# GpSimd splits the expert weights: a constant factor in tensor-scalar instructions, the loop written out

## Chip, cores and metric

The kernel runs on one core of one Trainium2 chip. The metric is the device time of one execution in microseconds (us). The kernel before took 873.93, 878.08 and 880.64 us in three runs; the median is 878.08 us. The profiled execution, from which all rows below are taken, took 876.1 us.

## What is computed

Four layers, each an attention over a short context followed by a feed-forward block, on `x` of 4 batches of 512 tokens with 128 features. Each adds its result to `x`:

```python
x = x + _L0_xattn_ref(_layernorm(x), ctx_1024, ...)   # 16 heads, 32 keys
x = x + _L0_ffn_ref(_layernorm(x), ...)               # experts: 8, two chosen
x = x + _L1_xattn_ref(_layernorm(x), ctx_1024, mask, ...)
x = x + _L1_ffn_ref(_layernorm(x), ...)               # experts: 8 and a shared one
x = x + _L2_xattn_ref(_layernorm(x), ctx_1024, ...)
x = x + _L2_ffn_ref(_layernorm(x), ...)               # layer norm, gelu, layer norm
x = x + _L3_xattn_ref(_layernorm(x), ctx_1024, ...)
x = x + _L3_ffn_ref(_layernorm(x), ...)               # experts: 12, three chosen
```

The expert weights of layers 0, 1 and 3 are f32 in memory. The kernel multiplies them by 64 and holds each as a sum of two f16 numbers, a high and a low part, so that TensorE can multiply in f16 with three products in place of one f32 product. This change concerns the making of these two parts.

## The kernel before, in words

Each engine has an instruction stream of its own, written out by hand, and semaphores order them. The eight stages follow each other as a0, f0, a1, f1, a2, f2, a3, f3 (attention and feed-forward of layers 0 to 3), each over the four batches. Stages a0, a2 and a3 run the same function `heads`. In every stage VectorE (DVE) does the softmax reductions, the layer norm of the batch to come (`ln_step`, lines 1343 to 1364: many instructions on 128x4 numbers and a few on 128x128) and the sums into `X`; line 1465 ends a batch of `heads`, line 1579 a batch of f0.

The weights come in 56 pieces of 128x384 numbers. SyncE (SP) loads a piece into one of two buffers `raw` (line 372), and first waits until GpSimd (POOL) has counted the piece that lay there as used (`raw_used`, line 364). Behind the sixth piece SP issues a few other loads (lines 366 to 371), behind the last one the filling of a table in memory with zeros (lines 376 and 377). POOL takes the pieces in order in a loop of 28 rounds of two. For each piece it waits for the load (line 478), multiplies by 64 into `scaled` in f32 (line 479), multiplies by 64 into the high part in f16 (line 480), drains (line 481: the next instruction waits until the earlier ones have written), and takes the difference of the two as the low part (line 482). The factor is a second tensor operand: `scale64`, one number per partition, read again for each element. Ahead of the loop POOL makes small constants (lines 448 to 458) and block matrices of the keys (`keys_apart`, line 464); behind it, keys of layer 2 (line 464 again), and then its part of f1 (line 497).

TensorE waits for 6 pieces ahead of f0, for 24 ahead of f1 and for all 56 ahead of f3 (lines 1057, 1121, 1194); DVE waits for all 56 ahead of a3 (line 1662).

Of the kernel before, what the change touches and what calls it, by code (L numbers as in the profile page):

```python
# [23 lines left out]
ALU = mybir.AluOpType  # L24
# [3 lines left out]
P = 128  # L28
# [12 lines left out]
WSCALE = 64.0  # L41
# [12 lines left out]
PIECE = 384  # L54
PIECES = W_COLS // PIECE
# [61 lines left out]
def bcast(ap, axis, count):  # L117

    shape = list(ap.shape)
    shape.insert(axis, count)  # L120
    return ap.unsqueeze(axis).to_broadcast(shape)


def build(nc, x, ctx, attw, cols, rows, biases, router, moe_w, mlp_w, bdown, mask1, mask2, consts, out):
    stack = ExitStack()
    with stack:
        def sb(name, shape, dt=F32):
            return stack.enter_context(nc.sbuf_tensor(name, shape, dt))
# [16 lines left out]
        raw = [raws[:, i, :] for i in range(2)]  # L145
        scaleds = sb("scaleds", [P, 2, PIECE])
        scaled = [scaleds[:, i, :] for i in range(2)]
        scale64 = sb("scale64", [P, 1])
        WHL = sb("WHL", [P, W_COLS // P, 2, P], F16)
# [194 lines left out]
        def place(e):  # L344

            return (0, AT_LAST) if e == S1 - 1 else (e % 2, 0)
# [3 lines left out]
        def _(sp):  # L350
# [31 lines left out]
            def load_rows(n):  # L382

                h, g = divmod(n, GROUPS)
                if g == 0:
                    sp.wait_ge(sent[h], 16 * HTILES * TOP3)
                if n >= RING:
                    sp.wait_ge(s["xs_mm"], n - RING + 1)
                    sp.wait_ge(s["dest"], n - RING + 1)
                for j in range(g * GROUP, min(JOBS, (g + 1) * GROUP)):  # L390
                    e = fixed_expert(j)
                    if e is not None:
                        at = slice(e * SLOTS, e * SLOTS + P)
                    else:
                        if j == FIRST_OPEN:
                            sp.wait_ge(s["map"], h + 1)
                        m = PLACES * h + job_place(j)
                        _, ats = nc.values_load_multi_w_load_instructions(
                            job_row[0:1, m:m + 1], engines=(mybir.EngineType.SP,), min_val=0, max_val=ROWS3 - P,
                            skip_runtime_bounds_check_because="made from counts that add up to the rows of the table")  # L400
                        at = bass.ds(ats[0], P)
                    sp.dma_start(xsort[:, n % RING, j % GROUP, :], xs_d[h][at, :]).then_inc(xs_ld[n % RING], 16)
# [43 lines left out]
        @block.gpsimd  # L446
        def _(pool):
            nc.gpsimd.memset(ones[:, :], 1.0).then_inc(pre["const"], 1)
            nc.gpsimd.memset(ones16[:, :], 1.0).then_inc(pre["const"], 1)
            nc.gpsimd.memset(onesb[:, :], 1.0).then_inc(pre["const"], 1)  # L450
            pool.wait_ge(ld["const"], 16)
            nc.gpsimd.tensor_copy(tri16[:, :], kc[:, K_TRI:K_TRI + P]).then_inc(pre["const"], 1)
            nc.gpsimd.memset(before[:, 0, :], 0.0).then_inc(pre["const"], 1)
            nc.gpsimd.memset(scale64[:, :], WSCALE).then_inc(pre["const"], 1)
            nc.gpsimd.memset(zeros[:, :], 0.0).then_inc(pre["const"], 1)
            nc.gpsimd.memset(bd[:, :], 0.0).then_inc(pre["const"], 1)
            nc.gpsimd.tensor_copy(ident16[:, :], ident).then_inc(pre["const"], 1)
            nc.gpsimd.iota(spare[:, :], [[P, FILLS]], base=PLANES, channel_multiplier=1).then_inc(pre["const"], 1)
            pool.wait_ge(pre["const"], 10)

            def keys_apart(l):
                pool.wait_ge(pre["kT"], l + 1)
                for b in range(BATCHES):
                    ins = nc.gpsimd.tensor_tensor(kbd[l][:, b, :, :], bcast(kT[:, l, b, :], 1, HEADS),
                                                  bcast(headm, 2, KEYS), ALU.mult)
                ins.then_inc(pre["kbd"], 1)

            keys_apart(0)
            keys_apart(3)

            def cut(n, at):
                here = bass.ds((2 * at + n) * (PIECE // P), PIECE // P)
                factor = scale64[:, :].to_broadcast([P, PIECE])

                def parts(a):
                    return a.rearrange("p (c n) -> p c n", n=P)

                pool.wait_ge(ld_w[n], 16 * (at + 1))
                nc.gpsimd.tensor_tensor(scaled[n], raw[n], factor, ALU.mult)
                nc.gpsimd.tensor_tensor(WHL[:, here, 0, :], parts(raw[n]), parts(factor), ALU.mult)  # L480
                pool.drain()  # L481
                nc.gpsimd.tensor_tensor(WHL[:, here, 1, :], parts(scaled[n]), WHL[:, here, 0, :], ALU.subtract)\  # L482
                    .then_inc(w["raw_used"], 1)

            with pool.Fori(0, PIECES // 2) as i:
                cut(0, i)
                cut(1, i)
            pool.wait_ge(A[0]["x"], BATCHES)
            keys_apart(2)

            s = F[1]
            with pool.Fori(0, BATCHES) as b:
                for e in range(S1):
                    j, at = place(e)
                    for c in range(2):
                        pool.wait_ge(s["hh"], 2 * (S1 * b + e) + c + 1)
                        nc.gpsimd.tensor_tensor(hl[:, j, at + c, :], big[:, j, at + c, :], hh[:, j, at + c, :],  # L497
                                                ALU.subtract).then_inc(s["split"], 1)

            s = F[3]  # L500
            pool.wait_ge(ld["zero"], 32 * HALVES)

            def send_rows(b):
                h = b // HALF
                pool.wait_ge(ld["rows3"], 16 * TOP3 * (b + 1))
                pool.wait_ge(s["slot"], b + 1)
                for t in range(TILES):
                    for k in range(TOP3):
                        at = bass.IndirectOffsetOnAxis(ap=slot3[:, TILES * b + t, k:k + 1], axis=0)
                        pool.indirect_dma_start(xs_d[h], at, thrice[b % 2][:, t, k, :], None).then_inc(sent[h], 16)  # L510

            def send_result(i):
                h, j = divmod(i, JOBS)
                n = GROUPS * h + j // GROUP
                pool.wait_ge(s["y"], i + 1)
                if j % GROUP == 0:
                    pool.wait_ge(s["dest"], n + 1)
                pool.indirect_dma_start(yp_d[h], bass.IndirectOffsetOnAxis(ap=dest3[:, n, j % GROUP:j % GROUP + 1], axis=0),  # L518
                                        y_out[:, n % STORES, j % GROUP, :], None).then_inc(y_sent[n % STORES], 16)

            def tags(b):

                for t in range(TILES):
                    ins = nc.gpsimd.iota(thrice[b][:, t, :, 2 * P:ROW].bitcast(I32).rearrange("p k d -> p (k d)"),  # L524
                                         [[SLOTS, TOP3]], base=P * (TILES * b + t), channel_multiplier=1)
                ins.then_inc(s["tags"], 1)

            pool.wait_ge(M["x"], BATCHES)
            tags(0)
            pool.wait_ge(s["tags"], 1)  # L530
            send_rows(0)
            pool.wait_ge(A[3]["x"], BATCHES + ROUND0[3])
            tags(1)
            pool.wait_ge(s["tags"], 2)
            send_rows(1)
            for i in range(HALVES * JOBS):
                if i == 13:
                    send_rows(2)
                if i == 18:
                    send_rows(3)  # L540
                send_result(i)
# [1650 lines left out]
```

## Time and profile before

| | |
|---|---|
| median of three runs | 878.08 us (873.93 to 880.64) |
| profiled execution | 876.1 us, of which 874.3 us is the span from first to last instruction |
| busy in the span: TensorE, DVE, ACT, POOL | 665.2, 674.2, 342.6, 361.0 us |
| POOL's three instructions of a piece (lines 479, 480, 482) | 47.7 + 46.2 + 55.1 us, 56 of each |

A row of a group of instructions says: line, engine, operation, output and inputs, shapes, count, then busy us and mean ns of one, then the engine's idle time just before these instructions and what ended it. A row of the timeline says: start, duration, engine, line, operation, and in brackets the idle time before it.

### The profile page before, as it was taken

The numbers are of one execution on the slowest core, as the hardware profiler recorded it, in microseconds if no ns is written. First come the engines' busy times: TensorE is split into PE (matmuls) and PEld (weight loads), VectorE is DVE, ScalarE is ACT, GpSimd is POOL, SyncE is SP. The second block draws the span as 40 slices with busy tenths as digits, with TensorE's granted clock in tenths as the row PEclk, the third lists the DMA queues.
The fourth block names the chain that finished last, engine by engine and source line by source line (L and its number), as shares of the span: only waits on it lengthen the run. The fifth ranks groups of instructions, "written<-read, shape, count | busy, mean of one in ns | idle before, by whom it ended". The sixth has DMA issues, their size and how long they took to land.

```text
span 874.3 us, 16093 instructions
## 1 busy us (share of the span) xinstructions
PE 665.2 (76%) x4781; PEld 427.4 (49%) x4781; DVE 674.2 (77%) x2214; ACT 342.6 (39%) x594; POOL 361.0 (41%) x392
## 2 busy tenths in 40 slices
PE   4298764658789888888879977998981198969990
PEld 3165531223455545555446623546661077757870
DVE  6989899999878797979987746857885078836694
ACT  1143232112234646464434422546440166636550
POOL 2979998970005454444410000000006435776551
PEclk9688777789669999999979955969995599979996
DMA  4232222289999970000000000000002233232414
GB/s 144 59 87 72 73 63 73 64 146 156 59 98 157 75 1 0 0 0 1 1 1 0 1 0 1 0 1 1 0 28 84 64 97 100 62 101 81 131 48 123
DMA packets 97469, 49.28 MB, mean 56 GB/s; under 512 B 34571, under 2 KB 94883, under 8 KB 97412
## 3 DMA queue, kind: packets, MB, share of 16 engines
q1 hardware_dynamic: 93636, 40.81, 32.2%
q0 software_dynamic: 3776, 7.77, 2.7%
q8 instruction: 30, 0.49, 0.3%
q14 instruction: 27, 0.22, 0.1%
HBM read 22.33 MB, written 23.07 MB: 52 GB/s over the span
## 4 chain that ended last, share of the span: by engine, by line
PE 32%; issue 28%; POOL 19%; POOLq 8%; DVE 7%; ACT 3%; DMA 2%; SPq 1%; DVEq 0%; ACTq 0%
POOLq L481 7%; POOL hl L497 7%; POOL WHL L480 5%; POOL xs_d L510 4%; PE pb L1247 3%; PE pb L1187 3%; PE pb L885 3%; PE pb L904 2%; POOL WHL L482 2%; PE pb L1170 2%; PE pb L1265 2%; PE pb L895 2%; PE pb L815 2%; PE pb L816 2%; PE pb L817 2%
## 5 line engine op out<-in xcount | busy, mean ns | idle before, releaser
L497 POOL TENSOR_TENSOR hl<-big,hh 128x512 f16<-128x512 f32 x72 | 83.4, 1179 | 165.6 <-ACT hh L694 165.6
L815 PE MATMUL pb<-WHL,hh 128*128 128x128 f16 (+2 forms) x352 | 80.6, 262 | 34.9 <-POOL hl L497 20.5
L518 POOL DMA_INDIRECT yp_d<-kbd,dest x70 | 70.8, 1012 | 65.8 <-DVE kbd L1987 57.6
L1978 DVE TENSOR_TENSOR hl<-big,hl 128x512 f16<-128x512 f32 x70 | 48.7, 696 | 52.3 <-ACT hl L738 51.0
L816 PE MATMUL pb<-WHL,hl 128*128 128x128 f16 (+2 forms) x352 | 79.8, 260 | 0.0
L817 PE MATMUL pb<-WHL,hh 128*128 128x128 f16 (+2 forms) x352 | 79.3, 259 | 0.0
L815 PE MATMUL pb<-xhl,WHL 128*128 (+1 forms) x152 | 60.3, 397 | 20.2 <-DVE xhl L1544 17.6
L694 ACT ACTIVATE hh<-big 128x512 f16<-128x512 f32 x72 | 44.3, 630 | 58.6 <-DVE big L1919 58.6
L524 POOL IOTA xhl<- 128x3 int32 x4 | 0.4, 126 | 159.4 <-DVE X L2070 159.4
L815 PEld LDWEIGHTS pb<-WHL,hh 128*128 128x128 f16 x352 | 35.5, 101 | 61.4 <-issue 19.4
L482 POOL TENSOR_TENSOR WHL<-scaleds,WHL 128x384 f32 x56 | 55.1, 985 | 13.1 <-issue 13.1
L816 PE MATMUL pb<-xhl,WHL 128*128 (+1 forms) x152 | 60.1, 396 | 0.0
L1919 DVE SCALAR_TENSOR_TENSOR big<-pb,big 128x512 f32<-128x512 f32 x72 | 46.5, 684 | 17.5 <-ACT big L691 14.5
L817 PE MATMUL pb<-xhl,WHL 128*128 (+1 forms) x152 | 59.9, 394 | 0.0
L583 ACT ACTIVATE big<-big 128x512 f32<-128x512 f32 x48 | 30.2, 630 | 74.6 <-DVE big L1408 74.6
L733 ACT ACTIVATE big<-pb 128x512 f32<-128x512 f32 x70 | 41.5, 596 | 41.7 <-PE pb L817 41.4
L1187 PE MATMUL pb<-WHL,hl 128*128 (+1 forms) x280 | 54.9, 276 | 2.1 <-DVE kbd L1987 2.0
L1364 DVE TENSOR_SCALAR xn<-X,mean_x,rstd_x 128x128 f32<-128x128 f32 (+1 forms) x128 | 54.7, 468 | 1.0
L885 PE MATMUL pb<-kbd,att 128*128 128x512 f32 (+1 forms) x96 | 54.9, 659 | 0.7
L815 PE MATMUL pb<-hl,WHL 128*128 128x128 f16 x280 | 52.5, 224 | 0.0
L817 PE MATMUL pb<-hl,WHL 128*128 128x128 f16 x280 | 52.4, 223 | 0.0
L816 PE MATMUL pb<-hl,WHL 128*128 128x128 f16 x280 | 52.4, 223 | 0.0
(275 smaller groups left out, 1902.0 us busy)
## 6 DMA issues: line engine op xcount, KB each, us to landing
xs_d<-zeros SPq DMA_DIRECT2D x2, 6912.0 KB, 64.5
raws<-moe_w SPq DMA_DIRECT2D x56, 192.0 KB, 2.4
hh<-xs_d SPq DMA_DIRECT2D x70, 64.5 KB
xhl<-big SPq DMA_DIRECT2D x6, 256.0 KB
att<-big SPq DMA_DIRECT2D x6, 256.0 KB
kbd<-yp_d SPq DMA_DIRECT2D x6, 256.0 KB, 3.6
big<-yp_d SPq DMA_DIRECT2D x6, 256.0 KB
yp_d<-kbd,dest POOLq DMA_INDIRECT x70
```

What stands on the lines that cost most here:

```text
L481: pool.drain()
L482: nc.gpsimd.tensor_tensor(WHL[:, here, 1, :], parts(scaled[n]), WHL[:, here, 0, :], ALU.subtract)\
L497: nc.gpsimd.tensor_tensor(hl[:, j, at + c, :], big[:, j, at + c, :], hh[:, j, at + c, :], ALU.subtract).then_inc(s["split"], 1)
L518: pool.indirect_dma_start(yp_d[h], bass.IndirectOffsetOnAxis(ap=dest3[:, n, j % GROUP:j % GROUP + 1], axis=0), y_out[:, n % STORES, j % GR ...
L815: mm(dst, sh, mh, start=start, stop=False)
L816: mm(dst, sl, mh, start=False, stop=False)
L817: return mm(dst, sh, ml, start=False, stop=stop)
L885: ins = mm(pb[t % 2][:, :], qT[:, t * P:(t + 1) * P], kbd[l][:, b, :, :].rearrange("p h k -> p (h k)"), start=True, stop=l != 2)
L1187: mm(bank[:, 0:2 * P], h_hi[i % 2][:, tok], wflat[:, bass.ds(here, 2 * P)], start=c == 0, stop=False, skip_group_check=True)
L1364: ins = ts_(dst(t), src(t), mean[:, t:t + 1], rstd[:, t:t + 1], ALU.subtract, ALU.mult)
L1919: stt(big[:, j, at + c, :], pb[2 + c][:, :], 1.0 / WSCALE, big[:, j, at + c, :], ALU.mult, ALU.mult).then_inc(s["prod"], 1)
L1978: tt(h_lo[i % 2], h_full[i % 2], h_hi[i % 2], ALU.subtract).then_inc(s["split"], 1)
```

## The change

```diff
             def cut(n, at):
-                here = bass.ds((2 * at + n) * (PIECE // P), PIECE // P)
-                factor = scale64[:, :].to_broadcast([P, PIECE])
+                here = slice((2 * at + n) * (PIECE // P), (2 * at + n + 1) * (PIECE // P))
 
                 def parts(a):
                     return a.rearrange("p (c n) -> p c n", n=P)
 
                 pool.wait_ge(ld_w[n], 16 * (at + 1))
-                nc.gpsimd.tensor_tensor(scaled[n], raw[n], factor, ALU.mult)
-                nc.gpsimd.tensor_tensor(WHL[:, here, 0, :], parts(raw[n]), parts(factor), ALU.mult)
+                nc.gpsimd.tensor_scalar(WHL[:, here, 0, :], parts(raw[n]), WSCALE, None, ALU.mult)
+                nc.gpsimd.tensor_scalar(scaled[n], raw[n], WSCALE, None, ALU.mult)
                 pool.drain()
                 nc.gpsimd.tensor_tensor(WHL[:, here, 1, :], parts(scaled[n]), WHL[:, here, 0, :], ALU.subtract)\
                     .then_inc(w["raw_used"], 1)
 
-            with pool.Fori(0, PIECES // 2) as i:
+            for i in range(PIECES // 2):
                 cut(0, i)
                 cut(1, i)
```

The two multiplications take the factor as a constant in the instruction, and the high part is made first. The loop is unrolled when the program is built, so the place in `WHL` is a fixed address instead of one worked out in registers. The drain, the subtraction, the buffers and the waits stay, and so do the streams of the other engines.

Below is POOL's stream in the loop of before, from the first multiplication of one round to the branch back. `raws` holds the two buffers, `scaleds` the f32 products, `WHL` the parts; ISA and REGISTER_ALU rows are work on registers.

```order
L479 TENSOR_TENSOR scaleds<-raws,scale 128x384 [waits ld_w0]
L480 ISA
L480 TENSOR_TENSOR WHL<-raws,scale 128x3x128
L482 ISA
L482 TENSOR_TENSOR WHL<-scaleds,WHL 128x3x128
L479 TENSOR_TENSOR scaleds<-raws,scale 128x384 [waits ld_w1]
L480 ISA
L480 TENSOR_TENSOR WHL<-raws,scale 128x3x128
L482 ISA
L482 TENSOR_TENSOR WHL<-scaleds,WHL 128x3x128
L485 REGISTER_ALU
L485 COMPARE_AND_BRANCH
```

The same two pieces in the changed kernel, here the last two of the 56, and what follows them (the line numbers from 474 on are one lower):

```order
L478 TENSOR_SCALAR WHL<-raws 128x3x128 [waits ld_w0]
L479 TENSOR_SCALAR scaleds<-raws 128x384
L481 TENSOR_TENSOR WHL<-scaleds,WHL 128x3x128
L478 TENSOR_SCALAR WHL<-raws 128x3x128 [waits ld_w1]
L479 TENSOR_SCALAR scaleds<-raws 128x384
L481 TENSOR_TENSOR WHL<-scaleds,WHL 128x3x128
L464 TENSOR_TENSOR kbd<-kT,kc 128x512 [waits pre_kT,heads_x]
```

The register work and the branch are gone, two of three instructions have one tensor input in place of two, and the order of the three is another. Nothing else stands elsewhere.

## Rows read from the trace of the kernel before

**Rows 1.** Busy time: stretch, length, PE, PEld, DVE, ACT, POOL, granted clock, DMA, GB/s.

```profile
25.70:188.30 162.60, 104.53 (x481) 62.03 (x482) 151.10 (x402) 43.69 (x68) 144.71 (x170) 0.75 0.29 78
192.40:260.00 67.60, 50.26 (x217) 29.29 (x216) 58.98 (x279) 17.54 (x28) 0.00 (x0) 0.76 1.39 106
```

**Rows 2.** Groups of instructions, POOL, 0 to 190 us.

```profile
L482 POOL TENSOR_TENSOR WHL<-scaleds,WHL 128x384 f32 x56 | 55.1, 985 | 13.1 <-issue 13.1
L479 POOL TENSOR_TENSOR scaleds<-raws,scale 128x384 f32<-128x384 f32 x56 | 47.7, 852 | 4.8 <-DMA raws<-moe_w 4.8
L480 POOL TENSOR_TENSOR WHL<-raws,scale 128x384 f32 x56 | 46.2, 825 | 0.0
L464 POOL TENSOR_TENSOR kbd<-kT,kc 128x512 f32<-128x512 f32 x10 | 10.3, 1059 | 9.2 <-ACT kT L552 9.2
L455 POOL MEMSET zeros<- 128x256 f16 x1 | 0.3, 305 | 0.0
...
L457 POOL CAST ident<-kc 128x128 f16<-128x128 f32 x1 | 0.3, 280 | 0.0
...
L448 POOL MEMSET ones<- 128x128 f32 x1 | 0.2, 204 | 0.3 <-POOLq L2184 0.3
```

**Rows 3.** Groups of instructions, DVE, 26 to 188 us (POOL splits weights).

```profile
L1880 DVE SCALAR_TENSOR_TENSOR att<-pb,cw,att 128x128 f32<-128x128 f32 x56 | 19.1, 342 | 0.2
...
L1359 DVE TENSOR_TENSOR tmp_x<-tmp_x,var_x 128x4 f32<-128x4 f32 x20 | 10.2, 512 | 0.3
```

**Rows 4.** Groups of instructions, DVE, 193 to 260 us (POOL idle).

```profile
L1880 DVE SCALAR_TENSOR_TENSOR att<-pb,cw,att 128x128 f32<-128x128 f32 x56 | 19.6, 349 | 0.8
...
L1359 DVE TENSOR_TENSOR tmp_x<-tmp_x,var_x 128x4 f32<-128x4 f32 x14 | 2.2, 157 | 0.2
```

**Rows 5.** Timeline, DVE, near 66 us.

```profile
65.61 0.74 DVE L1359 TENSOR_TENSOR tmp_x<-tmp_x,var_x 128x4 f32<-128x4 f32 x1
66.39 0.75 DVE L1361 SCALAR_TENSOR_TENSOR rstd_x<-tmp_x,rstd_x 128x4 f32<-128x4 f32 x1
```

**Rows 6.** Timeline, POOL, the same stretch and on to the next piece.

```profile
65.42 0.92 POOL L482 TENSOR_TENSOR WHL<-scaleds,WHL 128x384 f32 x1 [0.24 <-issue]
66.29 0.83 POOL L479 TENSOR_TENSOR scaleds<-raws,scale 128x384 f32<-128x384 f32 x1
67.08 0.83 POOL L480 TENSOR_TENSOR WHL<-raws,scale 128x384 f32 x1
68.13 0.91 POOL L482 TENSOR_TENSOR WHL<-scaleds,WHL 128x384 f32 x1 [0.23 <-issue]
```

**Rows 7.** Timeline, DVE, adds that end batches of a0, f0 and a3.

```profile
58.01 0.69 DVE L1465 TENSOR_TENSOR X<-pb,X 128x512 f32 x1 [1.67 <-PE pb L918]
...
77.01 0.69 DVE L1465 TENSOR_TENSOR X<-pb,X 128x512 f32 x1 [1.67 <-PE pb L918]
...
155.57 0.69 DVE L1579 TENSOR_TENSOR X<-att,X 128x512 f32 x1 [0.43 <-issue]
...
186.78 0.78 DVE L1579 TENSOR_TENSOR X<-att,X 128x512 f32 x1 [0.18 <-issue]
...
209.37 0.69 DVE L1579 TENSOR_TENSOR X<-att,X 128x512 f32<-128x512 f32 x1
...
616.88 0.69 DVE L1465 TENSOR_TENSOR X<-pb,X 128x512 f32 x1 [0.67 <-PE pb L918]
...
629.74 0.69 DVE L1465 TENSOR_TENSOR X<-pb,X 128x512 f32 x1 [0.67 <-PE pb L918]
```

**Rows 8.** Timeline, POOL, from the end of the split to f1.

```profile
188.29 4.06 POOL L464 TENSOR_TENSOR kbd<-kT,kc 128x512 f32<-128x512 f32 x4
262.85 2.27 POOL L497 TENSOR_TENSOR hl<-big,hh 128x512 f16<-128x512 f32 x2 [70.50 <-ACT hh L694]
```

**Rows 9.** The page's DMA issues: output and input, queue, count, size, us to landing.

```profile
raws<-moe_w SPq DMA_DIRECT2D x56, 192.0 KB, 2.4
```

**Rows 10.** Timeline, PE, the first product of f1.

```profile
257.85 0.61 PE L815 MATMUL pb<-xhl,WHL 128*128 128x512 f16 x1
```

**Rows 11.** The page's chain that ended last, by line.

```profile
POOLq L481 7%; POOL hl L497 7%; POOL WHL L480 5%; POOL xs_d L510 4%; PE pb L1247 3%; PE pb L1187 3%; PE pb L885 3%; PE pb L904 2%; POOL WHL L482 2%; PE pb L1170 2%; PE pb L1265 2%; PE pb L895 2%; PE pb L815 2%; PE pb L816 2%; PE pb L817 2%
```

## The prediction, made before the changed kernel ran

> **What bounds the kernel now.** I read the chain of waits first, and it misleads here: it gives POOL's drain at L481 7% of the span and L480 and L482 some per cent more [rows 11]. But nobody waits for these weights when they are made. POOL's last piece is done by 188.3 us, its own next stage starts only at 262.85 us after 70.5 us of idle time [rows 8], and TensorE uses the first f1 weights, which need 24 of the 56 pieces, at 257.85 us [rows 10]. The chain runs through POOL because it steps back along that engine where it finds no releaser.
>
> The busy time by stretch, read second, shows who bounds that time: from 25.7 to 188.3 us DVE is busy 151.10 of 162.60 us (93%), TensorE 104.53, ACT 43.69, POOL 144.71 [rows 1]. So POOL can matter only through DVE, and the groups of DVE's instructions, read third, show that it does. The 128x4 product at L1359 takes 512 ns on average while POOL splits weights and 157 ns while POOL is idle; L1880, with one input in PSUM, takes 342 and 349 [rows 3, 4]. The timelines of both engines side by side show how: L1359 starts at 65.61 and ends at 66.35, when POOL's L482 ends (66.34); L1361 starts at 66.39 and ends at 67.14, when POOL's L479 ends (67.12) [rows 5, 6]. A DVE instruction with two SBUF inputs waits until the POOL instruction in progress is over.
>
> What this costs is seen where equal work runs with and without POOL. A batch of a0 takes 77.01 - 58.01 = 19.00 us, the same batch of a3 takes 629.74 - 616.88 = 12.86; a batch of f0 takes 186.78 - 155.57 = 31.21 us, the next, nearly all with POOL idle, 209.37 - 186.78 = 22.59 [rows 7]. That is 32% and 28% of the time. I take 30%: of the 162.6 us of the split, about 48.8 us are lost.
>
> **The change, part by part.** *The two multiplications.* They took 0.83 us each, L482 0.92 [rows 6]. The trace has no tensor-scalar on POOL. The nearest row is the one operation with one tensor input, the cast at L457: 280 ns for 128 numbers per partition. From there to 384 numbers I need a slope. Instructions without an input (the memsets of 128 and of 256 numbers) grow by (305 - 204) / 128 = 0.79 ns per number, instructions with two inputs (L480 with 384, L464 with 512) by (1059 - 825) / 128 = 1.83 [rows 2]. So the bounds are 280 + 256 x 0.79 = 482 and 280 + 256 x 1.83 = 748 ns; the middle, one input lying between none and two, is 0.62 us. Taking the three rows less kindly, it could be as slow as today's 0.83, or slower, since no row shows the operation; that is a rival.
>
> *The register work.* Between the end of L480 and L482 lie 0.24 us [rows 6], drain and address together. The drain stays; the address goes. Bounds are 0 and 0.24 us; I take 0.15 for what stays, near the upper one because the drain waits for the same writes. *The branch* and the registers at a round's start lie beside L482 and show no idle time; removing them is free. *The longer stream* (280 rows in place of 126) has to be fetched; POOL is not waited for, so a pause of a microsecond or two there costs nothing, and while POOL pauses DVE gains. *The order* of the two multiplications changes nothing: the drain waits for both.
>
> *The period of a piece.* Starts lie 0.04 us closer than the durations say (66.29 + 0.83 against 67.08) [rows 6]. A piece now takes 68.13 - 65.42 = 2.71 us; with multiplications of t it takes 0.87 + (t - 0.04) + t + 0.15 = 0.98 + 2t, so 2.22 us for t = 0.62. But a buffer is loaded again only after it is counted as used, and the load takes 2.4 us [rows 9], with the signals about 2.45. With two buffers, two pieces take the longer of 2 x 2.22 and 2.22 + 2.45 = 4.67 us. Today it is 5.42, just over 2.71 + 2.45 = 5.16. So of the 0.98 us that POOL saves in two pieces, 0.23 turn into waits for loads. The split then lasts 28 x 4.67 + 10.8 = 141.6 us, where 10.8 is what it has today beyond 56 x 2.71: waits for loads (4.8 [rows 2]) and stretched instructions. It ends near 167 us instead of 188.3, and the zero fill behind it starts some 20 us earlier; nothing waits for that.
>
> *What DVE gets back.* A DVE instruction that comes while a POOL instruction of length d runs waits half of d on average, so the loss per unit of DVE's own progress goes with the sum of the squares of d over the period. Now: 2 x 0.83^2 + 0.92^2 = 2.22 us^2 in 162.6 / 56 = 2.90 us, or 0.767. After: 2 x 0.62^2 + 0.92^2 = 1.62 in 141.6 / 56 = 2.53, or 0.638. Loss against progress is 0.30 / 0.70 = 0.429 now, and 0.429 x 0.638 / 0.767 = 0.357 after, which is 26.3% of the time. 26.3% of 141.6 us is 37.2 us, where 48.8 were lost. **Saved: 11.6 us.** If the whole 0.24 us gap stayed, it would be half a microsecond less. The saving stands at the end, since behind 188 us DVE is still busy 58.98 of 67.60 us [rows 1] and starts each next stage that much sooner; from f1 on nothing changes.
>
> The sum is made against the profiled execution, 876.1 us: 876.1 - 11.6 = 864.5 us. That execution lies 2.0 us under the median of 878.1.
>
> **The same sum for other lengths t.** The lower bound 0.48 gives 2 x 0.48 + 0.98 = 1.94 and 4.39 for two pieces, 133.7 us of split, 23.4% or 31.4 us lost: 17.4 saved, 858.7 us. The upper bound 0.75 gives 149.7 us and 43.7 lost: 5.1 saved, 871 us. These are the forecast's own range, 859 to 871.
>
> **A page weighed against the rows.** By the rows, two inputs cost 1.83 ns per number and the price of one input is open between 0.79 and 1.83. The Trainium skill, GPSIMD Engine Reference, sections 2.1 and 3.1, says that two inputs time-multiplex one read port, at about 2.5 cycles per number, while a body of at most two operations is bound by the port at 1.03 cycles; at its 1.2 GHz I estimate 2.1 and 0.86 ns. The rows' 1.83 is below the first. By the page's second figure t would be near the lower bound, and the sum near the first rival's; no run here shows it yet. The Trainium skill, SBUF — State Buffer, section "Who interferes with whom", says that a DVE instruction with two SBUF inputs contends with any POOL instruction that reads SBUF, the second to issue blocking until the first is over; that agrees with L1359's 512 against 157 ns, and it speaks against hoping that one-input instructions would leave DVE alone.
>
> **The rivals.** *First, cheaper:* one input costs what no input costs, 204 + 256 x 0.79 = 0.41 us. Two pieces take 4.25 us, the split 129.8 us, and 22.2% or 28.8 us are lost: 20.0 saved, 856 us. The memset's slope speaks for it, the cast's 280 ns against the memset's 204 for as many numbers against. Should one-input instructions not block DVE at all, 0.92^2 alone would remain in the sum and the time would be near 850; no row here shows a POOL instruction that reads SBUF and lets DVE pass, so this gets little of the chance.
>
> *Second, no change:* a tensor-scalar costs what the tensor-tensor costs, t = 0.83. The factor at L480 is one number per partition, and if POOL's loop is bound by its arithmetic rather than by its reads, dropping that input frees nothing. Two pieces take 5.28 us, and 0.4 us are saved: 876 us. For it speaks that f16 or f32 output makes little difference (852 and 825 ns [rows 2]); against it that the cast, scaled, is under 0.75.
>
> *Third, slower:* the tensor-scalar takes longer than the tensor-tensor. The place is L478 and L479; the break-even is t = 0.83, and from about t = 0.97 on the kernel is over 1% slower. At t = 1.06, what POOL needs today for 512 numbers with two inputs (L464), the split lasts 184.4 us, 63.5 us are lost and the time is 891 us. For it speaks that this operation has two steps and a constant to be read out of the instruction, and no row prices them; against it the cast.
>
> **How the numbers follow.** About 1% (9 us) is what a measurement of this kernel can tell from no change. The forecast (t from 0.48 to 0.75, 859 to 871 us) has 50%; the first rival, with the still cheaper cases, 14%; t from 0.75 to 0.95 (871 to 885 us), the second rival among them, 18%; the third rival beyond that 18%. A gain of over 1% against the median means below 869.3 us: t below about 0.71, 44 of the forecast's 50 and the 14, so 58%. Slower by over 1% is the third rival, 18%. The rest, 24%, is within 1%. The range of 8 in 10 leaves out most of the third rival and the rarest cheap cases: 851 to 886 us.
>
> **What would show it.** Right: the two tensor-scalar groups at 0.5 to 0.75 us each; POOL's last low part near 167 us; idle time of POOL before each second piece, ended by the load of raws; L1359 clearly under 512 ns while POOL splits and still above 157; a0's batch near 18 us and f0's second near 29. Wrong: a tensor-scalar group at 0.83 us or more, or a0 and f0 as long as before although POOL is done sooner. In that case DVE's waits were not what held these stages, and the 30% is the step that fails.

## The result and the profile after

The changed kernel took 853.44 us (median of four runs, 846.12 to 855.34) against 876.93 us for the kernel before in the same comparison. The ratio is 0.9715, 95% interval 0.9645 to 0.9784: 2.9% faster. The prediction was 864.5 us, so the direction was right, but the gain of 23.5 us is twice the 11.6 us forecast. The profiled execution took 855.34 us, with a span of 852.3 us.

POOL's groups of instructions (0 to 260 us; columns as in [rows 2]) show the price of the new instructions:

```profile
L479 POOL TENSOR_SCALAR scaleds<-raws 128x384 f32<-128x384 f32 x56 | 68.6, 1225 | 0.0
L478 POOL TENSOR_SCALAR WHL<-raws 128x384 f16<-128x384 f32 x56 | 67.2, 1201 | 4.0 <-DMA raws<-moe_w 4.0
L481 POOL TENSOR_TENSOR WHL<-scaleds,WHL 128x384 f16<-128x384 f32 x56 | 53.0, 946 | 8.9 <-issue 1.1
```

The tensor-scalar is not cheaper than the tensor-tensor: 1.20 and 1.23 us where [rows 2] have 0.83 and 0.85. By itself that is the third rival's case, and POOL's split ends later than before, not sooner (POOL's timeline: the key products that follow the split at once, and the first instruction of f1):

```profile
223.96 4.06 POOL L464 TENSOR_TENSOR kbd<-kT,kc 128x512 f32<-128x512 f32 x4
239.76 1.16 POOL L496 TENSOR_TENSOR hl<-big,hh 128x512 f16<-128x512 f32 x1 [11.74 <-ACT hh L693]
```

In [rows 8] the split ended at 188.3 us and f1's first POOL instruction began at 262.85 us. So POOL works 36 us longer, and f1 still begins 23.1 us sooner: the whole gain is made ahead of f1. DVE's groups while POOL splits (26 to 224 us) answer to [rows 3]:

```profile
L1879 DVE SCALAR_TENSOR_TENSOR att<-pb,cw,att 128x128 f32<-128x128 f32 x112 | 38.8, 346 | 1.1
...
L1358 DVE TENSOR_TENSOR tmp_x<-tmp_x,var_x 128x4 f32<-128x4 f32 x35 | 9.0, 257 | 0.6
```

The 128x4 product takes 257 ns where it took 512, though POOL's instructions are longer; 157 ns is its time with POOL idle [rows 4]. How that can be is seen in the timelines of DVE and of POOL side by side:

```profile
57.67 0.77 DVE L1360 SCALAR_TENSOR_TENSOR rstd_x<-tmp_x,rstd_x 128x4 f32<-128x4 f32 x1
58.47 0.43 DVE L1356 SCALAR_TENSOR_TENSOR tmp_x<-rstd_x 128x4 f32<-128x4 f32 x1
58.94 0.16 DVE L1358 TENSOR_TENSOR tmp_x<-tmp_x,var_x 128x4 f32<-128x4 f32 x1
...
59.67 0.37 DVE L1360 SCALAR_TENSOR_TENSOR rstd_x<-tmp_x,rstd_x 128x4 f32<-128x4 f32 x1
```

```profile
57.48 0.94 POOL L481 TENSOR_TENSOR WHL<-scaleds,WHL 128x384 f16<-128x384 f32 x1
58.39 1.16 POOL L478 TENSOR_SCALAR WHL<-raws 128x384 f16<-128x384 f32 x1
59.52 1.16 POOL L479 TENSOR_SCALAR scaleds<-raws 128x384 f32<-128x384 f32 x1
```

The first DVE instruction comes during the tensor-tensor and ends with it (58.44 against 58.42), as in [rows 5, 6]. The second comes 0.08 us into the tensor-scalar L478 and ends at 58.90, 0.51 us after that one's start and 0.65 us ahead of its end. The third comes later in the same tensor-scalar and takes its free 0.16 us. The fourth ends at 60.04, again 0.52 us after the start of L479. So a tensor-scalar holds DVE for its first part alone. The rest of this trace agrees: where L1358 or L1360 began in the first 0.25 us of a tensor-scalar that ran unhindered, it ended 0.51 to 0.52 us after that one's start, and where one began more than 0.33 us into it, it was not held.

The batches (DVE's adds, to compare with [rows 7]: a0's first two, then f0's first three):

```profile
51.58 0.69 DVE L1464 TENSOR_TENSOR X<-pb,X 128x512 f32 x1 [0.65 <-PE pb L917]
...
64.85 0.69 DVE L1464 TENSOR_TENSOR X<-pb,X 128x512 f32 x1 [0.59 <-PE pb L917]
...
126.07 0.89 DVE L1578 TENSOR_TENSOR X<-att,X 128x512 f32 x1 [0.43 <-issue]
...
149.35 0.69 DVE L1578 TENSOR_TENSOR X<-att,X 128x512 f32 x1 [0.18 <-issue]
...
172.34 1.18 DVE L1578 TENSOR_TENSOR X<-att,X 128x512 f32<-128x512 f32 x1
```

a0's batch takes 13.3 us in place of 19.0, f0's first 23.3 in place of 31.2. The third f0 add comes 37.0 us sooner than in [rows 7], yet f1 begins only 23.1 us sooner. Some of the gain is given back in between, in the rest of f0 and in a1, where POOL now still splits. Busy time by stretch for a1, first in the kernel before (POOL idle), then in the changed one (length, then PE, PEld, DVE, ACT, POOL):

```profile
225.90:263.00 37.10, 30.45 (x115) 19.71 (x116) 30.15 (x148) 12.57 (x22) 0.15 (x1) 0.59 1.55 68
```

```profile
192.30:240.00 47.70, 33.28 (x115) 21.86 (x116) 41.54 (x148) 12.55 (x22) 34.49 (x34) 0.53 0.64 116
```

DVE's same 148 instructions take 41.5 us in place of 30.2, and the stage 47.7 in place of 37.1. Taken one by one from f0's last add to f1, they lose 12.5 us: 5.6 where they met a tensor-scalar, 4.6 where they met the subtraction and 2.3 at the key products behind the split. So the tensor-scalars are cheaper for DVE, but not free.

### The profile page after: what moved, and what is told of

Same layout as the page of the kernel before. It is cut to its first block, busy times and chain, and to the rows that moved or that the text cites. A ratio compares the mean times of both kernels' runs of the same rounds, so it can differ in the third digit from the quotient of the medians.

```text
span 852.3 us, 15896 instructions
## 1 busy us (share of the span) xinstructions
PE 662.8 (78%) x4781; PEld 425.7 (50%) x4781; DVE 651.1 (76%) x2214; ACT 342.3 (40%) x594; POOL 407.4 (48%) x392
## 4 chain that ended last, share of the span: by engine, by line
PE 32%; POOL 27%; issue 20%; POOLq 8%; DVE 7%; ACT 3%; DMA 2%; SPq 1%; DVEq 0%; ACTq 0%
POOL scaleds L479 8%; POOLq L480 8%; POOL hl L496 7%; POOL WHL L481 6%; POOL xs_d L509 4%; PE pb L1246 3%; PE pb L884 3%; PE pb L1186 3%; PE pb L903 3%; PE pb L1169 2%; PE pb L1264 2%; PE pb L894 2%; PE pb L815 2%; PE pb L814 2%; PE pb L816 2%
## 5 line engine op out<-in xcount | busy, mean ns | idle before, releaser
L517 POOL DMA_INDIRECT yp_d<-kbd,dest x70 | 75.9, 1085 | 60.7 <-DVE kbd L1986 49.1
L478 POOL TENSOR_SCALAR WHL<-raws 128x384 f16<-128x384 f32 x56 | 67.2, 1201 | 4.0 <-DMA raws<-moe_w 4.0
L479 POOL TENSOR_SCALAR scaleds<-raws 128x384 f32<-128x384 f32 x56 | 68.6, 1225 | 0.0
L732 ACT ACTIVATE big<-pb 128x512 f32<-128x512 f32 x70 | 41.5, 596 | 41.4 <-PE pb L816 41.1
L481 POOL TENSOR_TENSOR WHL<-scaleds,WHL 128x384 f16<-128x384 f32 x56 | 53.0, 946 | 8.9 <-issue 1.1
L509 POOL DMA_INDIRECT xs_d<-xhl,slot x24 | 24.6, 1024 | 65.0 <-DVE slot L1729 58.0
L1363 DVE TENSOR_SCALAR xn<-X,mean_x,rstd_x 128x128 f32<-128x128 f32 (+1 forms) x128 | 52.7, 466 | 1.0
```

Source lines behind the costliest of these rows:

```text
L478: nc.gpsimd.tensor_scalar(WHL[:, here, 0, :], parts(raw[n]), WSCALE, None, ALU.mult)
L479: nc.gpsimd.tensor_scalar(scaled[n], raw[n], WSCALE, None, ALU.mult)
```

## The experiments

The theory after these rows: while POOL reads SBUF, a DVE instruction with two SBUF inputs waits. A POOL instruction with two inputs reads to its end; one with one input is done with reading early and works on. Longest waits, from the timelines: 0.36 us for the tensor-scalar (0.52 less DVE's own 0.16), 0.69 and 0.77 us for the two kinds of tensor-tensor. The comparisons below share later runs of the kernel before (medians 875.5 to 876.8 us). An edit is shown against the changed kernel, and line numbers are those of each run's own kernel.

**The written-out loop alone.**

```diff
-                nc.gpsimd.tensor_scalar(WHL[:, here, 0, :], parts(raw[n]), WSCALE, None, ALU.mult)
-                nc.gpsimd.tensor_scalar(scaled[n], raw[n], WSCALE, None, ALU.mult)
+                factor = scale64[:, :].to_broadcast([P, PIECE])
+                nc.gpsimd.tensor_tensor(scaled[n], raw[n], factor, ALU.mult)
+                nc.gpsimd.tensor_tensor(WHL[:, here, 0, :], parts(raw[n]), parts(factor), ALU.mult)
```

> The loop over the pieces is written out as in the changed kernel, but both multiplications are the tensor-tensor instructions of before. Theory (the kind of instruction does it: a tensor-tensor keeps a DVE instruction with two SBUF inputs waiting to its end, a tensor-scalar only for about its first half microsecond): the multiplications take 0.83 us as before, a piece about 2.65 us, the split ends near 185 us, L1359 stays above 450 ns while POOL splits, the batches of a0 stay at 19 us, and the time is that of before within 1% (868 to 880 us). Rival (the written-out loop, without registers and branch, does it): the time is that of the changed kernel, 846 to 856 us, with batches of a0 near 13.3 us.

Measured: 875.49 us against 875.52, ratio 1.001 (0.9979 to 1.004). The two adds below (DVE's timeline) make an a0 batch of 19.5 us:

```profile
59.34 0.69 DVE L1466 TENSOR_TENSOR X<-pb,X 128x512 f32 x1 [2.22 <-PE pb L919]
...
78.86 0.69 DVE L1466 TENSOR_TENSOR X<-pb,X 128x512 f32 x1 [1.45 <-PE pb L919]
```

The loop, its registers and its branch are worth nothing; the kind of the two multiplications makes the gain.

**One tensor-scalar of two.**

```diff
-                nc.gpsimd.tensor_scalar(scaled[n], raw[n], WSCALE, None, ALU.mult)
+                factor = scale64[:, :].to_broadcast([P, PIECE])
+                nc.gpsimd.tensor_tensor(scaled[n], raw[n], factor, ALU.mult)
```

> As the changed kernel, but the f32 product is again a tensor-tensor; only the high part is a tensor-scalar. Theory (a tensor-scalar blocks for a longest wait of 0.36 us, a tensor-tensor of 0.83 us for 0.69, one of 0.92 us for 0.77; the loss goes with the sum of their squares over the period): 0.36^2 + 0.69^2 + 0.77^2 = 1.20 us^2 in a piece of about 3.0 us, between 1.55 in 2.9 for before and 0.85 in 3.5 for the changed kernel: about half of the gain, 860 to 870 us, a0's batch 15 to 17.5 us. Rival (it is the length of the POOL instructions that DVE waits for, whatever their kind): 1.20, 0.83 and 0.92 us give more loss than before, 880 us or more.

Measured: 858.84 us, ratio 0.9812 (0.9782 to 0.9842), so 17 us of gain, a little more than the range expected; a0's batch took 14.2 us (51.79 to 65.97), below the 15 to 17.5 expected. More than half of the gain comes from one of the two instructions, since with the shorter tensor-tensor the split ends at 205 us and a1 loses less (40.2 us from f0's last add to f1, against 48.2 in the changed kernel). The rival, by which DVE waits for the whole length of a POOL instruction whatever its kind, is excluded.

**The order of the two.** The two multiplications change places.

> The changed kernel with the order of the two multiplications as before: f32 product first, then the high part. Theory: the order changes nothing, since the drain waits for both: 849 to 857 us, the changed kernel's time within 1%. Rival (the order is part of the gain, since the f32 product now lies just before the drain): between 860 and 877 us.

Measured: 853.75 us, ratio 0.9744 (0.9707 to 0.9781). The order is nothing.

**No second input anywhere.** The low part is set to zero, so the products lose it.

```diff
-                nc.gpsimd.tensor_tensor(WHL[:, here, 1, :], parts(scaled[n]), WHL[:, here, 0, :], ALU.subtract)\
-                    .then_inc(w["raw_used"], 1)
+                nc.gpsimd.memset(WHL[:, here, 1, :], 0.0).then_inc(w["raw_used"], 1)
```

> The changed kernel without the subtraction: the low part is set to zero by a memset in its place, so the products lose their low weight part. Only tensor-scalar instructions then read SBUF on POOL during the split. Theory: the loss that is left in the changed kernel comes mostly from the subtraction (waits of up to 0.77 us), so the batches of a0 come down to about 13 us as in a3, f0's to 22 or 23, a memset takes about 0.4 us, the split ends near 185 us, and the time is 826 to 842 us. Rival (a tensor-scalar of 1.17 us blocks DVE like any other, and the gain came from elsewhere): the batches stay as in the changed kernel or get longer, 850 us or more.

Measured: 830.61 us, ratio 0.949 (0.9459 to 0.9521). The next two a0 adds stand 12.9 us apart, as in a3:

```profile
62.12 0.69 DVE L1463 TENSOR_TENSOR X<-pb,X 128x512 f32 x1 [0.55 <-PE pb L916]
...
75.00 0.69 DVE L1463 TENSOR_TENSOR X<-pb,X 128x512 f32<-128x512 f32 x1 [0.33 <-PE pb L916]
```

The tensor-scalars of 1.2 us cost these batches of a0 next to nothing; what the changed kernel still loses there, it loses to the subtraction. A memset, which reads nothing, does not hold DVE at all (timelines of DVE and POOL):

```profile
121.31 0.16 DVE L1357 TENSOR_TENSOR tmp_x<-tmp_x,var_x 128x4 f32<-128x4 f32 x1
121.51 0.16 DVE L1359 SCALAR_TENSOR_TENSOR rstd_x<-tmp_x,rstd_x 128x4 f32<-128x4 f32 x1
```

```profile
121.18 0.42 POOL L481 MEMSET WHL<- 128x384 f16 x1
```

**The subtraction in thirds.**

```diff
-                nc.gpsimd.tensor_tensor(WHL[:, here, 1, :], parts(scaled[n]), WHL[:, here, 0, :], ALU.subtract)\
-                    .then_inc(w["raw_used"], 1)
+                for c in range(PIECE // P):
+                    at_c = (2 * at + n) * (PIECE // P) + c
+                    ins = nc.gpsimd.tensor_tensor(WHL[:, at_c, 1, :], scaled[n][:, c * P:(c + 1) * P],
+                                                  WHL[:, at_c, 0, :], ALU.subtract)
+                ins.then_inc(w["raw_used"], 1)
```

> The changed kernel with the subtraction as three tensor-tensor instructions of 128 numbers in place of one of 384. Theory (what counts is how long one POOL instruction keeps the read port; a tensor-tensor does to its end): a third takes about 0.37 us, so the longest wait falls from 0.77 to about 0.22 us, a0's batch comes down from 13.3 to 15.1 us to about 13, f0's from 23 to about 21. But the three take about 0.2 us longer together than the one, the split ends near 230 us, later than now, and reaches into a1 and to the start of f1: 840 to 851 us. Rival (it is the total time that the subtraction takes, not its pieces): 853 to 860 us.

Measured: 855.48 us, ratio 0.9737 (0.9681 to 0.9793): the rival's number, but not for its reason. a0's first batches (13.2 us) and f0's (20.9 us) came down as the theory says, and f0's end came 11 us sooner than in the changed kernel. Then f1 waited for POOL itself. Its timeline shows no idle time ahead of f1:

```profile
240.40 4.06 POOL L464 TENSOR_TENSOR kbd<-kT,kc 128x512 f32<-128x512 f32 x4
244.42 4.48 POOL L499 TENSOR_TENSOR hl<-big,hh 128x512 f16<-128x512 f32 x4
```

A third took 0.43 us, not 0.37, and the split lasted until 240 us; TensorE then waited 21.3 us for POOL's first part of f1 (0.9 us for two such parts in the changed kernel). POOL, off the path in both kernels, had become the bound of f1's start.

**How long one input holds DVE: half the size.**

```diff
-                nc.gpsimd.tensor_scalar(scaled[n], raw[n], WSCALE, None, ALU.mult)
+                for c in range(2):
+                    part = slice(c * (PIECE // 2), (c + 1) * (PIECE // 2))
+                    nc.gpsimd.tensor_scalar(scaled[n][:, part], raw[n][:, part], WSCALE, None, ALU.mult)
```

> The changed kernel with the f32 product as two tensor-scalar instructions of 192 numbers. Theory (a tensor-scalar keeps the port only while its input is read, about 0.9 ns per number): a DVE instruction that waits for a half ends about 0.33 to 0.37 us after its start, where it is 0.52 us after that of one of 384 numbers, and a half takes about 0.65 us. Rival (the hold is a fixed start of the instruction): it ends 0.52 us after the start of a half too. The time is within 2% of the changed kernel's.

Measured: 844.17 us in one run. Timelines of DVE and POOL near 105 us:

```profile
104.22 0.28 DVE L1360 TENSOR_TENSOR tmp_x<-tmp_x,var_x 128x4 f32<-128x4 f32 x1
...
105.84 0.29 DVE L1362 SCALAR_TENSOR_TENSOR rstd_x<-tmp_x,rstd_x 128x4 f32<-128x4 f32 x1
```

```profile
103.98 1.17 POOL L478 TENSOR_SCALAR WHL<-raws 128x384 f16<-128x384 f32 x1
105.12 1.34 POOL L481 TENSOR_SCALAR scaleds<-raws 128x192 f32<-128x192 f32 x2
```

Behind the whole instruction DVE ends 0.52 us after its start (104.50). The second half starts near 105.77 (the first is 0.69 us long and they overlap by 0.04), and DVE ends at 106.13, 0.36 us after it. So 192 numbers more hold DVE for 0.16 us more, 0.83 ns per number, while the instruction itself grows by 1.17 - 0.69 = 0.48 us, 2.5 ns per number. The hold is not a fixed start, and it does not go with the instruction's length. That it is the reading of the input is the simplest account, and the memset above fits it; no run shows the reading by itself.

**The other one-input operation.** The f32 product is a plain copy, the low part the difference of copy and piece: it is zero, so the products lose it.

> The changed kernel with a plain f32 copy of the piece in place of the f32 product, and the low part as the difference of the copy and the piece, so zero: the weights' low part is lost. It measures POOL's other operation with one tensor input at the full size. Theory (one input keeps the port only while it is read): a DVE instruction that waits for the copy ends about 0.5 us after its start, as with the tensor-scalar, or at its end if the copy is shorter than that; the copy itself takes 0.48 to 0.75 us by the prediction's slopes. Rival (the early release belongs to the tensor-scalar alone): DVE waits to the copy's end however long it is. Time 840 to 860 us.

Measured: 847.28 us in one run. The copy's group, and a DVE instruction and a copy that meet (timelines):

```profile
L479 POOL COPY scaleds<-raws 128x384 f32<-128x384 f32 x56 | 31.6, 564 | 0.0
```

```profile
56.57 0.41 DVE L1358 TENSOR_TENSOR tmp_x<-tmp_x,var_x 128x4 f32<-128x4 f32 x1
```

```profile
56.47 0.49 POOL L479 COPY scaleds<-raws 128x384 f32<-128x384 f32 x1
```

An unhindered copy takes about 0.50 us and DVE goes on at its end, again 0.51 us after its start. Copy and tensor-scalar hold DVE equally long; the tensor-scalar only works longer afterwards. The prediction's price of 0.48 to 0.75 us was right for a copy. But the shorter instruction did not buy what its length promised: the split ended 34 us sooner than in the changed kernel (190.4 us), and f1 began only 1.8 us sooner (238.00). f0's first two batches took 26.3 and 25.5 us in place of 23.3 and 23.0: the holds followed each other more closely, and the subtraction of two f32 inputs was itself longer (0.99 us against 0.91).

**The pieces that nobody needs yet, later.** 24 pieces are split at the start, 32 behind POOL's part of f1; the zero fill goes ahead of their loads.

> The changed kernel, but only the 24 pieces of layers 0 and 1 are split at the start; the other 32 are split behind POOL's part of f1, and the zero fill is issued ahead of their loads. Theory (the split costs through DVE where DVE sets the pace, that is in a0, f0 and a1; f1 and a2 have more room on DVE): f0 and a1 run without POOL, f1's first POOL instruction comes near 215 to 220 us in place of 239.8, a2 gets some us longer, and the time is 828 to 842 us. Rival (the pieces cost the same wherever they are): 848 to 858 us.

Measured: 915.99 us, ratio 1.0452 (1.041 to 1.0494), slower than both. f1's first POOL instruction came at 216.5 us, as expected, but among POOL's waits there is now a very long one:

```profile
POOL WHL L481 <- DMA raws<-moe_w: 135.0, 2, 131.9
```

SP issued the fill, two transfers of 6912 KB and two small ones, only when POOL took up the split again. These issues kept SP from 399.0 to 505.5 us, and the next piece's load came behind them: POOL waited 131.9 us. The miss is in the place of the fill, not in that of the split. In the next run SP issues the fill behind the load of the 26th piece (the lines of the edit that do this; the split stays where it was moved):

```diff
                 sp.dma_start(raw[n % 2], moe_w[:, n * PIECE:(n + 1) * PIECE]).then_inc(ld_w[n % 2], 16)
+                if n == PIECES_L1 + 1:
+                    fill()
```

> The later split again, with the zero fill issued right behind the load of the 26th piece, so that no load of a later piece queues behind it (in the run before, one waited 131.9 us). Theory (the split costs where DVE sets the pace): f1's first POOL instruction near 216 us as in the run before (239.8 in the changed kernel), the pieces split from about 394 to 502 us, through a2 and the start of f2, a2's batches of 14.1 us grow by at most 2 us, and the time is 830 to 842 us. Rival (the pieces cost the same wherever they are made): 848 to 858 us.

Measured: 832.87 us, ratio 0.9529 (0.9486 to 0.9572), the fastest kernel here that keeps both parts, 20 us ahead of the changed one. What the split costs in a2 is seen in the busy time of that stage (from f1's last add to a2's last), changed kernel (POOL idle) and this one:

```profile
423.50:485.10 61.60, 58.19 (x315) 36.64 (x313) 44.47 (x167) 24.77 (x42) 0.00 (x0) 0.94 0.00 1
```

```profile
402.30:465.00 62.70, 57.73 (x312) 36.85 (x312) 50.92 (x167) 24.77 (x42) 59.59 (x57) 0.93 0.22 60
```

DVE is busy 6 us longer, and the stage grows by 1 us: TensorE is busy nearly all the time there, and DVE's waits for its products (L1402, here L1409) shrink from 11.1 to 6.3 us. The later split is not free elsewhere: of the 23.7 us by which f1 begins sooner than in the changed kernel, 16.0 are left at the end of the profiled execution.

**The same place with tensor-tensor.**

> The kernel before with its tensor-tensor multiplications, the loop written out, and the same later place for the last 32 pieces. Theory: a0 keeps its 19 us batches, since the first 24 pieces are split there; f0 and a1 run without POOL; a2 is now slowed by instructions that block to their end, by 2 to 5 us a batch: 850 to 865 us, between 10 and 25 us faster than before and slower than the tensor-scalar kernel with the same places. Rival (the place does nothing): 868 to 880 us.

Measured: 867.59 us, ratio 0.9905 (0.9871 to 0.9938), a little slower than expected and just under the rival's 868. But the place did something: f1 began at 226.7 us, 36 us sooner than before. Most of that was lost again behind it, and a2, the same stretch as above, shows why the kind of instruction matters there too:

```profile
417.70:499.20 81.50, 69.00 (x312) 43.21 (x312) 63.89 (x167) 24.75 (x42) 69.35 (x84) 0.77 0.23 66
```

The stage takes 81.5 us in place of 61.6 for DVE's same 167 instructions. TensorE's waits for DVE's `att` grow from 0.7 to 7.1 us, and its granted clock, a mean over the stretch, falls from 0.94 to 0.77. That DVE's longer waits bring both about is the reading of these rows; no run separates the clock from the waits.

**A cast for the high part.**

```diff
-                nc.gpsimd.tensor_scalar(WHL[:, here, 0, :], parts(raw[n]), WSCALE, None, ALU.mult)
                 nc.gpsimd.tensor_scalar(scaled[n], raw[n], WSCALE, None, ALU.mult)
+                pool.drain()
+                nc.gpsimd.tensor_copy(WHL[:, here, 0, :], parts(scaled[n]))
```

> The changed kernel, but the high part is made by a cast of the f32 product (a one-input copy, 0.50 us for 384 numbers in the run with the copy) behind a drain, in place of a second tensor-scalar of 1.17 us. Theory (both keep the port equally long, 0.36 us of possible wait, but the shorter instruction ends the split sooner): a piece takes about 2.9 us in place of 3.4, the split ends near 195 us in place of 224, a0 and f0 are as in the changed kernel or a little slower per batch, a1 runs mostly without POOL and gets most of its 10 us back: 838 to 850 us. Rival (what DVE loses goes with the number of holds in a given time, which rises as the pieces come faster): no change, 849 to 857 us.

Measured: 843.59 us, ratio 0.965 (0.9606 to 0.9693). The split ended at 197.7 us in place of 224, and a1, now mostly without POOL, took 41.0 us from f0's last add to f1 in place of 48.2. But a0 and f0, where the pieces now came faster, ended 2.5 us later, so f1 began 4.6 us sooner (235.14 against 239.76). The rest of the 10 us between the medians is not shown to come from the split (see the last section).

**Both together.**

> The cast for the high part and the later place of the last 32 pieces together. Theory: the shorter split of the first 24 pieces ends near 98 us in place of 112 and the later one near 480 in place of 502: 0 to 6 us faster than the later split with two tensor-scalars, 826 to 840 us. Rival (no loss is left to take away): the same time within 1% of it.

Measured: 836.74 us, ratio 0.9591 (0.9527 to 0.9655), within 1% of the later split alone. With the 32 pieces out of f0 and a1, no gain of a shorter split is left to be measured.

## Why the prediction was right and wrong

**What bounds the stretch: right.** That nobody waits for the weights, that DVE sets the pace of a0 and f0 and that POOL costs through DVE is shown by the kernel without a second input (a0's batch of 12.9 us) and by the later split. The 30% loss was a fair size: that kernel gained 45 us, of 48.8 put down as lost. One of its two rows was low, though: in the run with the late fill, f0's first two batches, without POOL, take 19.2 and 19.5 us, so that f0 had lost 38% and not 28%.

**The price of the two multiplications: wrong.** The step reads "the middle, one input lying between none and two, is 0.62 us". It measured 1.17 us (median of the 56), beyond the third rival's 1.06. A cast or a copy, the row from which it was carried over, does take 0.50 us for 384 numbers: the row was right for its own operation and says nothing of another one with as many inputs.

**What DVE waits for: wrong, and the larger error.** The step reads "A DVE instruction with two SBUF inputs waits until the POOL instruction in progress is over". That was read from rows which held tensor-tensor instructions alone, and for those it is right. POOL's tensor-scalar of 1.17 us holds DVE for 0.36 us. Put into the prediction's own sum, 1.17 us would have given 2 x 1.17^2 + 0.92^2 = 3.58 us^2 per piece, a split of 197 us, 36% or 71 us lost, and 899 us. The waits of the timelines instead, 2 x 0.36^2 + 0.77^2 = 0.85 in 3.51 us against 2 x 0.69^2 + 0.77^2 = 1.55 in 2.90, give 0.429 x 0.243 / 0.533 = 0.196 of loss against progress, 16.3% of 197 us or 32 us lost, and 859 us. The profiled execution took 855. So the two errors, one of +34 us and one of -40 us, nearly cancelled, and 864.5 came out near the truth by luck. The corrected sum does not give the single stages either: where it has 16.3% lost throughout, a0's first batch lost 3% (13.3 against 12.9 us) and a1 22% (47.7 against 37.1).

The step is also too narrow on DVE's side. Its tensor-scalars, which read one tensor (L1364 also one number per partition from each of two others), wait as well. In the kernel before L1364 is 0.32 us and L1355 0.46 us longer while POOL splits, where L1359 is 0.36 us longer (DVE's groups, first 26 to 188 us, then 193 to 260 us with POOL idle):

```profile
L1364 DVE TENSOR_SCALAR xn<-X,mean_x,rstd_x 128x128 f32 x16 | 10.1, 667 | 0.0
L1355 DVE TENSOR_SCALAR rstd_x<-var_x 128x4 int32<-128x4 int32 x6 | 3.8, 627 | 0.1
```

```profile
L1364 DVE TENSOR_SCALAR xn<-X,mean_x,rstd_x 128x128 f32 x8 | 2.4, 343 | 0.1
L1355 DVE TENSOR_SCALAR rstd_x<-var_x 128x4 int32<-128x4 int32 x4 | 0.7, 169 | 0.1
```

Since the 30% was taken from whole batches, this changes nothing in the sum.

Of the rules that were weighed, the Trainium skill, SBUF — State Buffer, section "Who interferes with whom", has the second engine blocked until the first one's instruction is over; here that fits POOL's tensor-tensor and its copy, with whose end DVE's instruction ends, and not its tensor-scalar, which let DVE go after 0.36 us of 1.17. The Trainium skill, GPSIMD Engine Reference, section 3.1, has a body of at most two operations bound by the port at 1.03 cycles, 0.86 ns by the prediction's estimate; the hold (0.83 ns per number) and the copy ((503 - 280) / 256 = 0.87 ns, with the cast of [rows 2]) agree with it, the tensor-scalar's 2.5 ns does not.

**The period of a piece:** the formula 0.98 + 2t gives 3.32 us and a split of 197 us; it took 198.1. The loads, of which the prediction had expected idle time before each second piece, held POOL up once, for 4.0 us (4.8 before), as the pieces became longer. **"From f1 on nothing changes": right;** behind f1's start both kernels run alike, 23 us apart (22.0 at the end). **"The saving stands at the end": right only in part.** The prediction had the split end sooner. As it ended later, a1 gave back 10.6 us of 33.7 (f0's last add, 225.3 against 191.6 us).

**The rivals.** The first one's side remark, that one-input instructions might not block DVE, came closest, and got almost no chance for want of a row. The second is excluded by the 1.17 us and by the time. The third had the price on the right side and the wrong consequence.

## What to carry to other kernels

When one engine's instructions hold up another engine, do not price them by their length alone: ask how long each holds the other engine, and read that from where the other engine's instruction ends relative to its start. Find this separately for each kind of instruction. Then place the work where the engine that it hinders has room: 19 pieces cost 1 us in a2, which TensorE bounds, and 10 pieces with the key products behind them some 10 us in a1, which DVE bounds. Making the helper faster is worth less than it looks if its holds only come closer together. And watch for the helper itself becoming late, or its loads queueing behind a large transfer, once it is moved.

## What the runs showed of the hardware

POOL's tensor-scalar with a constant takes 1.17 us for 384 numbers and 0.69 us for 192, longer than its tensor-tensor with a broadcast factor (0.83 us for 384) and more than twice its copy (0.50 us). A DVE instruction with two SBUF inputs can go on 0.36 us after such a tensor-scalar of 384 numbers began, and 0.20 us after one of 192 (0.36 less its own 0.16).

One more difference lies far from the split. Two stretches of f2, with the same work, in the changed kernel and in the one with the cast:

```profile
545.20:566.50 21.30, 19.92 (x77) 10.70 (x76) 11.38 (x49) 9.08 (x21) 0.00 (x0) 0.68 0.01 2
```

```profile
541.40:557.20 15.80, 13.85 (x77) 7.93 (x76) 11.39 (x49) 8.97 (x21) 0.00 (x0) 1.00 0.01 2
```

At a granted clock of 1.00 (2.4 GHz) this batch takes 15.8 us; where the clock is at its lower level (1.2 GHz) for part of it, 0.68 on average, it takes 21.3. So of the 8.0 us between the two spans only 4.6 lie ahead of f1. The profiled run of the halves shows the short form too: of the 10.1 us by which its span is shorter than the changed kernel's, 5.0 lie ahead of f1, so its 844 us against 853 is not all a gain of the split. Why the clock falls in one run and not in the other is not shown.
